# Folded weights with x, denominators ahead of value products, later context products, leaf parts on GpSimd, four raw up chunks in a two-layer decoder kernel on eight cores

**Profile.** The page is one execution under the profiler, slowest core; times in us unless marked ns, Lnnn a source line. Parts: engine busy times, 40 slices in busy tenths (PEclk is TensorE's granted clock), DMA queues, the critical chain, the costliest instruction groups (busy, mean ns, idle before and its releaser), DMA issues.

```text
span 48.6 us, 984 instructions; the slowest of 8 cores (44.6 to 48.6 us)
## 1 busy us (share of the span) xinstructions
PE 42.5 (87%) x362; PEld 32.4 (67%) x362; DVE 23.4 (48%) x67; ACT 18.9 (39%) x56; POOL 14.4 (30%) x40
## 2 busy tenths in 40 slices
PE   1999899999899999697999989999999999996300
PEld 1318666688667748686996434688899999993100
DVE  0001902395020282268998655554989695821200
ACT  0640250004469911346999423000080999025000
POOL 3870089800000000659000190034009099100000
PEclk9999999999999999999999999999999999999999
DMA  0447997399999989870000000000000000000010
GB/s 0 71 61 179 250 251 218 81 342 290 328 354 303 354 307 395 293 283 40 10 13 0 0 0 7 0 0 0 0 7 0 0 0 0 0 0 0 13 52 2
DMA packets 2028, 5.47 MB, mean 113 GB/s; under 512 B 607, under 2 KB 1383, under 8 KB 1767
## 3 DMA queue, kind: packets, MB, share of 16 engines
q1 hardware_dynamic: 1735, 5.28, 35.9%
q10 hardware_dynamic: 288, 0.13, 1.0%
HBM read 5.34 MB, written 0.07 MB: 111 GB/s over the span
## 4 chain that ended last, share of the span: by engine, by line
PE 80%; DVE 5%; ACT 4%; issue 3%; POOL 1%; DVEq 0%
PE bank L746 12%; PE bank L774 11%; PE bank L558 11%; PE bank L590 5%; PE bank L684 5%; PE bank L568 4%; PE bank L712 4%; PE bank L575 4%; PE bank L582 3%; PE bank L563 2%; PE bank L619 2%; PE bank L610 1%; PE bank L647 1%; ACT probT L316 1%; POOL rstd L233 1%
## 5 line engine op out<-in xcount | busy, mean ns | idle before, releaser
L558 PE MATMUL bank<-zero 128*128 128x128 f16 (+1 forms) x40 | 9.4, 350 | 1.0 <-DVE zero L396 1.0
L233 POOL TENSOR_TENSOR rstd<-ve,minushalf 128x1 f32<-128x1 f32 x3 | 1.7, 571 | 18.0 <-ACT square L328 10.1
L558 PEld LDWEIGHTS bank<-zero 128*128 128x128 f16 x40 | 4.1, 121 | 2.8 <-issue 1.5
L301 POOL TENSOR_TENSOR hid<-biased,taken 128x512 f32<-128x512 f32 x3 | 3.9, 1299 | 4.3 <-ACT biased L373 4.3
L373 ACT ACTIVATE biased<-bank,pc 128x128 f32<-128x128 f32 x8 | 2.3, 367 | 6.2 <-PE bank L746 6.2
L316 ACT ACTIVATE probT<-bank 120x512 f32<-120x512 f32 x4 | 2.3, 597 | 5.4 <-PE bank L582 5.4
L746 PE MATMUL bank<-x3nT,w_sb 128*128 128x128 f32 x32 | 4.2, 280 | 0.0
L746 PEld LDWEIGHTS bank<-x3nT,w_sb 128*128 128x128 f32 x32 | 3.8, 192 | 0.1
L774 PE MATMUL bank<-hid,w_sb 128*128 128x128 f32 x32 | 3.8, 277 | 0.0
L774 PEld LDWEIGHTS bank<-hid,w_sb 128*128 128x128 f32 x32 | 3.7, 192 | 0.0
L414 DVE TENSOR_REDUCE negmax<-bank 128x4 bf16<-128x480 f32 x4 | 2.4, 650 | 1.5 <-PE bank L568 1.5
(11 more groups left out here) (206 smaller groups left out, 86.0 us busy)
## 6 DMA issues: line engine op xcount, KB each, us to landing
w_sb<-in_w SPq DMA_DIRECT2D x2, 1536.0 KB, 14.5
down_sb<-in_down SPq DMA_DIRECT2D x1, 576.0 KB, 6.7
up_sb<-in_up SPq DMA_DIRECT2D x1, 576.0 KB, 8.0
pc<-in_packc SPq DMA_DIRECT2D x1, 301.5 KB, 4.3
pb<-in_packb SPq DMA_DIRECT2D x1, 193.0 KB, 3.7
leafb_sb<-in_leafb SPq DMA_DIRECT2D x1, 192.0 KB, 7.9
half_sb<-in_half SPq DMA_DIRECT2D x1, 96.0 KB, 8.8
px<-in_packx ACTq DMA_DIRECT2D x1, 64.5 KB, 1.8
```

Source lines behind the costliest of these rows:

```text
L301: pool.tensor_tensor(hid[:, 4 * g:4 * g + 4, :], biased[:, 4 * g:4 * g + 4, :], taken_of(g), ALU.mult).then_inc(s_hp, 1)
L558: pe.matmul(where[:, 0:cols], zero[:, :].broadcast_to([128, 128]), zero[:, :].broadcast_to([128, cols]), start=True, stop=True, skip_group ...
```

**Timings so far.**

- median of 3 runs (lowest, highest): 50.21 us (49.98, 50.41)
- the profiled execution: 50.58 us, of which the span of its slowest core is 48.6 us
- spans of the eight cores: 44.6 to 48.6 us
- chain of waits of core 4, share by engine: PE 80%, DVE 5%, ACT 4%, issue 3%
- busy share of the span, core 4: PE 87%, DVE 48%, ACT 39%, POOL 30%
- DMA: 5.47 MB, mean 113 GB/s

**Task.**

```python
x = x + L0_xattn(ctx, ctx, layernorm(x))      # 16 heads of 8, one 8x8 Wq, Wk, Wv for all heads, then Wo
x = x + L0_ffn(layernorm(x))                  # MoE: 2 shared experts, 16 routed (64 wide), top 4, exact gelu
x = x + L1_xattn(layernorm(x), ctx, mask)     # one head of 128, biased Wq Wk Wv Wo
x = x + L1_ffn(layernorm(x))                  # three tree-routed nets (q, k, v; 16 leaves of 64), then self-attention

def _layernorm(x, eps=1e-05): return (x - mean(x)) / sqrt(var(x) + eps)
# L0_ffn
probs = softmax(xt @ router_w.T); topk_p, topk_i = top_k(probs, 4)
act = gelu(up_r) * gate[:, :, None]           # gate: topk_p at the chosen experts, else 0
```

**Change tried.** Five things are changed.

1. Wq and Wk come with `packx` as 8 columns each, repeated over the 128 rows; the transfer `heads` is gone. DVE copies Wq into a row of 16 repeats (`wqrow`), and the fold is one product over 128 rows; the block mask holds 1/16 in place of 1. SP issues packk and x first and then waits for packx and packk; leafb and up0 move ahead of down0, the masks behind it. Memsets move from GpSimd to DVE; ctxpad moves behind the variance on DVE.
2. TensorE works all four `denominators` ahead of the `values`; the products of x with its bias move up between them, and fills go (40 to 21).
3. Context products move later: kT and vT behind L666, aK and cB behind the first spread of the MoE, C and V behind the last down product, vom into the second attention.
4. GpSimd makes the leaf parts in six passes (DVE and ACT had four).
5. `GELUS` is ((4, 6), (8, 9), (0, 4), (6, 8)): four raw chunks and not two. `x1nT` stands ahead of match_replace on DVE; `chosen` is a pass of its own, and GpSimd makes the sum's addends `lexp`.

The core of the diff:

```diff
-GELUS = ((2, 4), (8, 9), (0, 2), (4, 6), (6, 8))
+GELUS = ((4, 6), (8, 9), (0, 4), (6, 8))
...
-            sp.dma_start(heads[:, :], headw).then_inc(s_wh, 16)
             sp.dma_start(pk[:, :], packk).then_inc(s_pk, 16)
+            sp.dma_start(x_sb[:, :], x).then_inc(s_x, 16)
             sp.wait_ge(s_px, 16)
+            sp.wait_ge(s_pk, 16)
             sp.dma_start(pb[:, :], packb).then_inc(s_pb, 16)
             sp.dma_start(pc[:, :], packc).then_inc(s_pc, 16)
+            sp.dma_start(leafb_sb[:, :, :], leafb).then_inc(s_leafb, 16)
+            sp.dma_start(up0_sb[:, :], up0).then_inc(s_up0, 16)
             sp.dma_start(down0_sb[:, :, :], down0).then_inc(s_down0, 16)
             sp.dma_start(mask_sb[:, :], mask.broadcast_to([128, S2])).then_inc(s_mask, 16)
             sp.dma_start(maskT_sb[:, :], maskT).then_inc(s_maskT, 16)
-            sp.dma_start(up0_sb[:, :], up0).then_inc(s_up0, 16)
-            sp.dma_start(leafb_sb[:, :, :], leafb).then_inc(s_leafb, 16)
...
             act.dma_start(px[:, :], packx).then_inc(s_px, 16)
-            act.dma_start(x_sb[:, :], x).then_inc(s_x, 16)
...
             act.activation(tiny[:, 2:3], tiny[:, 0:1], ACT.Exp)
-            act.wait_ge(s_leaf, 2)
-            act.activation(lpart[1][:, :, :], lres[:, :, :], ACT.Copy).then_inc(s_leaf, 1)
+            act.wait_ge(s_mT, 2)
+            act.wait_ge(s_cp, 6)
+            act.activation(ccol[:, :], CTXP[0:S2, P_C:P_C + 1], ACT.Identity, scale=mscaleT[:, :], bias=mnegT[:, :]
+                           ).then_inc(s_ccol, 1)
+            act.activation(voT[:, :], CTXP[:, P_V:P_V + S2], ACT.Identity, bias=pc[:, C_BO:C_BO + 1]).then_inc(s_cpr, 1)
             act.wait_ge(s_xcTp, 1)
             act.activation(x2T[:, :], XT2[:, 0:T], ACT.Copy).then_inc(s_xcT, 1)
...
             dve.memset(zero[:, :], 0.0).then_inc(s_zero, 1)
-            dve.wait_ge(s_pk, 16)
-            dve.tensor_tensor(ctxpad[:, :, :], pk[:, None, CX_T:CX_T + S2].broadcast_to([D, PER, S2]),
-                              pk[:, CX_G:CX_G + PER, None].broadcast_to([D, PER, S2]), ALU.mult).then_inc(s_pad, 1)
+            dve.memset(onepad[:, :], 0.0).then_inc(s_zeros, 1)
+            dve.memset(vpad[:, :], 0.0).then_inc(s_zeros, 1)
+            dve.memset(minusid[:, :], 0.0).then_inc(s_zeros, 1)
+            dve.memset(ones[:, :], 1.0).then_inc(s_mid1, 1)
+            dve.memset(vom[:, DM:DM + 1], 1.0).then_inc(s_mid1, 1)
+            dve.wait_ge(s_px, 16)
+            dve.tensor_copy(wqrow[:, :, :], px[:, None, X_WQ:X_WQ + HD].broadcast_to([128, HEADS, HD])).then_inc(s_wq, 1)
...
             dve.tensor_scalar(ve0[:, :], mv[:, 1:2], EPS, None, ALU.add).then_inc(s_ln0, 1)
+            dve.wait_ge(s_pk, 16)
+            dve.tensor_tensor(ctxpad[:, :, :], pk[:, None, CX_T:CX_T + S2].broadcast_to([D, PER, S2]),
+                              pk[:, CX_G:CX_G + PER, None].broadcast_to([D, PER, S2]), ALU.mult).then_inc(s_pad, 1)
...
-            warm(6)
-            pe.wait_ge(s_wh, 16)
-            pe.matmul(FOLD[:, 0:D], heads[:, 0:D], heads[:, None, D:D + HD].broadcast_to([HD, HEADS, HD]), start=True, stop=True
-                      ).then_inc(s_fold, 1)
-            warm(2, cols=128)
-            pe.wait_ge(s_px, 16)
+            warm(4)
+            pe.wait_ge(s_wq, 1)
+            pe.matmul(FOLD[:, 0:D], wqrow[:, :, :].rearrange("p h e -> p (h e)"),
+                      px[:, None, X_WK:X_WK + HD].broadcast_to([128, HEADS, HD]), start=True, stop=True).then_inc(s_fold, 1)
             pe.wait_ge(s_cen, 2)
             pe.matmul(XC0[:, 0:T], cen[:, 0:D], px[:, X_T:X_T + T], start=True, stop=True).then_inc(s_xc0p, 1)
-            warm(3, cols=128)
+            warm(5, cols=128)
...
             pe.matmul(S1T[0:S2, 0:T], aKm[:, :], xnT[2][:, :], start=True, stop=False)
-            warm(1)
```

More of the change, by code:

```diff
@@ L54, with build @@
 C_END = C_B1 + NETS * CH
-P_K, P_B, P_C, P_V, P_M = 0, 120, 240, 248, 376
+P_C, P_V, P_M = 0, 128, 256
 H_END = NETS * 128
-def build(nc: bass.Bass, x, headw, packx, packk, packb, packc, half, mask, maskT, up0, down0, w1, w2, leafb, out):
+def build(nc: bass.Bass, x, packx, packk, packb, packc, half, mask, maskT, up0, down0, w1, w2, leafb, out):
     stack = ExitStack()
@@ L283, in _ @@
             pool.tensor_scalar(mneg[:, :], mask_sb[:, :], -NEG, NEG, ALU.mult, ALU.add).then_inc(s_mk, 1)
+            rstd_of(1)
+            pool.wait_ge(s_linv, 1)
+            pool.tensor_scalar(lexp[:, :], linv[:, :], -0.5, None, ALU.add).then_inc(s_lexp, 1)
             pool.wait_ge(s_cpr, 5)
@@ L463, in _ @@
             dve.tensor_copy(x1s[:, :], X1[:, 1:DM + 1]).then_inc(s_x1s, 1)
[L465 to L469 removed]
+            dve.wait_ge(s_lexp, 1)
+            dve.tensor_reduce(lsum[:, :], lexp[:, :], AX.X, ALU.add).then_inc(s_lsum, 1)
+            dve.wait_ge(s_lsum, 1)
+            dve.reciprocal(lrec[:, :], lsum[:, :]).then_inc(s_lrec, 1)
             dve.wait_ge(s_lrec, 1)
@@ L660, in _ @@
             pe.matmul(X1[:, 1:DM + 1], xb[:, :], cen[:, :], start=False, stop=False, skip_group_check=True)
-            pe.matmul(XT1[:, 0:T], cen[:, 0:D], xb[:, :], start=True, stop=False, skip_group_check=True)
-            warm(4, WARM0, 128)
+            less_max(2)
+            pe.wait_ge(s_pb, 16)
+            pe.matmul(CVO_P[:, 0:D], pb[:, B_WO:B_WO + 128], pb[:, B_WV:B_WV + 128], start=True, stop=True).then_inc(s_cvop, 1)
+            less_max(3)
+            denominators(1)
+            denominators(2)
@@ new lines, in _ @@
+            pe.wait_ge(s_cvoT, 1)
+            pe.matmul(CVO_P[:, 128:128 + DM], cvoT[:, :], cen[:, :], start=True, stop=True).then_inc(s_cvop, 1)
+            pe.matmul(XT1[:, 0:T], cen[:, 0:D], xb[:, :], start=True, stop=False, skip_group_check=True)
+            denominators(3)
+            pe.wait_ge(s_vp, 1)
+            for j in range(GROUPS):
+                values(j)
+            pe.wait_ge(s_cvoc, 1)
+            pe.wait_ge(s_pc, 16)
+            pe.matmul(CVO_P[:, 256:256 + D], pc[:, C_AQ:C_AQ + 128], cen[:, 0:D], start=True, stop=True).then_inc(s_aqp, 1)
@@ L675, in _ @@
-            pe.matmul(CTXP[:, P_V:P_V + S2], pc[:, C_AO:C_AO + 128], vT1[:, :], start=True, stop=True).then_inc(s_cp, 1)
             def moe_up(i, src):
@@ L870, in _layout @@
     for b in range(CORES):
-        packx = np.concatenate([f["x"][b].T, f["L0_xattn_bo"][:, None]], axis=1)
+        packx = np.concatenate([f["x"][b].T, f["L0_xattn_Wq"][rows % HD], f["L0_xattn_Wk"][rows % HD],
+                                f["L0_xattn_bo"][:, None]], axis=1)
         packk = np.concatenate([f["ctx_1024"][b].T, which], axis=1)
@@ L876, in _layout @@
         packb[0:S2, B_CTX:B_P0] = f["ctx_1024"][b]
-        own = {"x": np.ascontiguousarray(f["x"][b]), "headw": headw, "packx": np.ascontiguousarray(packx), "packk": np.ascontiguousarray(packk), "packb": packb,
+        own = {"x": np.ascontiguousarray(f["x"][b]), "packx": np.ascontiguousarray(packx), "packk": np.ascontiguousarray(packk), "packb": packb,
                "mask": np.ascontiguousarray(f["mask_BxS2_bk0"][b][None]),
@@ L881, in _layout @@
     return cores
-ORDER = ("x", "headw", "packx", "packk", "packb", "packc", "half", "mask", "maskT", "up0", "down0", "w1", "w2", "leafb")
+ORDER = ("x", "packx", "packk", "packb", "packc", "half", "mask", "maskT", "up0", "down0", "w1", "w2", "leafb")
 def kernel(**inputs):
```

179 lines of the change are left out of this document (77 added, 102 removed).

**Estimate beforehand.** The prediction took the slowest core as the bound, its chain mostly on TensorE and long at the lower clock. Gains of 0.8 + 1.4 + 0 + 0.1 = 2.3 us took the median from 50.21 to 47.9 us (46.8 to 49.3).

**Outcome.** Change in run time: -6.6%.

| | before | after |
|---|---|---|
| median, beside each other (lowest, highest; 4 runs each) | 50.31 us (49.98, 50.47) | 47.11 us (46.57, 47.99) |
| ratio, 95% interval | | 0.934 [0.923, 0.944] |
| profiled execution, span of its slowest core | 50.58, 48.6 us | 47.22, 45.5 us |
| spans of the eight cores | 44.6 to 48.6 us | 43.9 to 45.5 us |

The account below looks back on a forecast made before the run.

Parts of the forecast that it names:

- A: Fold and start, up to the scores: gain 0.8 us (0.3 to 1.0), fold starting at 3.2 and scores about 6.5.
- B: Scores to first exponential: 0 us, the clock rising as long behind the scores as before.
- C: First exponential to product of onT, denominators ahead of values: 7.20 becomes 5.79, gain 1.4 us (1.1 to 1.75).
- D: MoE, product of onT to x2: 0 us (0.4 either way); x1nT 0.64 sooner, given back by 512-wide passes.
- E: Second attention and GpSimd's leaf parts: together a gain of 0.1 us.
- The zero for GpSimd: Leaf and mask passes ahead of rstd1: cost 0, ending at 15.4 with slack 2 us, leafb landing by 8.5.
- The rival of late leaf parts: Leafb landing about 13.3 delays rstd1 by 2.6 us: 50.5 us, or 52.7; cost from a 10.6 landing; chance 0.05.
- in time for both engines: Mask transfers, now behind down0, land by 13.3 or so, where leafb stood: cost 0.
- The clock rival: Fewer fills and TensorE waits in the MoE let the clock fall to 1.2 GHz: 49.1 to 49.6 us, chance 0.13.
- The port rival: At the start, GpSimd's rstd0 waits behind VectorE's ctxpad: 0.2 us lost, 48.1 us, chance 0.17.

Follow-up runs that it names:

- e5: Kernel before with only the new start (folded weights with x, first transfers' order, memsets, ctxpad, start fills): 49.05 us, ratio 0.965.
- e6: Changed kernel without the two times five fills between fold and scores: 47.47 us, ratio 0.943 to the kernel before.
- e11: e10 with one more fill of 512 columns and two of 128 ahead of the fold: 45.12 us, ratio 0.889 to the kernel before.
- e1: Changed kernel with each group's values put back behind its denominators: 47.20 to 52.68 us, no interval; first exponential to product of onT 6.22 or 6.23.
- e3: Changed kernel with the Gelu groups put back to two raw chunks: 46.56 us, ratio 0.936 to the kernel before.
- e2: Changed kernel with the leaf parts given back from GpSimd to VectorE and ScalarE: 47.70 us, ratio 0.954 to the kernel before.
- e8: Changed kernel with two raw chunks, leafb ahead of packc and XT1's x product behind the values: 46.67 us, ratio 0.922 to the kernel before.
- e9: Changed kernel with ctxpad formed on VectorE ahead of the fold's masked copy: 47.12 us, no interval.
- e7: The changed kernel itself, run again beside e5 and e6: 46.69 us, ratio 0.925 to the kernel before.
- e12: e10 with ctxpad formed ahead of the fold's masked copy on VectorE: 45.70 us, ratio 0.915 to the kernel before.
- e10: e8 with mask and maskT issued ahead of up0 and down0: 46.22 us, ratio 0.921 to the kernel before.

**Why the prediction was right, and where it missed.**

**A, fold and start.** The steps held, the sizes not: packx, with two transfers issued beside it, landed at 3.1 to 3.2 and not at 2.85, so the fold stands at 3.40 to 3.78 (3.2 foreseen) and the scores at 6.57 to 6.96 (6.5). Before, they stood at 6.10 to 7.75. From core 4 to core 3 that is 0.33 us and not 0.8, and the cores that were earliest before gained nothing.

**B, from scores to first exponential: the step that failed.** "I let the clock rise as long behind the scores as now; then the slow core pays the same", so the term stood at zero. Before, five of eight cores had the first exponential behind 10.5 us, in the changed kernel one. From scores to it core 4 paid 4.34 before (core 3, later, 4.15), the late core 3.99 and 3.64 in the two profiles after. A core can still pay 4.34 (e5), but the work ahead of the scores sets how many do, and e6 and e11 show that in both directions. A and B together gave 1.3 to 2.3 us (e5) where the sum had 0.8: this, with C, is why the time is below the forecast. That the pair of cores in the table gives 0.68, near the 0.8, is luck: 0.33 from A and 0.35 from B, and against core 3 of before 0.80 and 0.16.

**C.** 5.61 and not 5.79: the 0.2 us are those by which the last exponential now starts nearer to the first (2.56 behind it; I left it at 2.78). Run e1 shows that 0.62 of the stage's 1.59 belongs to the values' place.

**D.** The net was 0.12 where I had 0, by the mechanism I gave: `x1nT` sooner, given back by passes of 512 columns. The near hit is in part luck, as two sizes cancel: `x1nT` came at 2.69 and not 2.46, and the scaled raw part 1.05 behind it and not 1.5. Run e3 prices the two sides: 0.94 gained, 0.82 lost.

**E.** 0.19 for 0.1. The zero for GpSimd was wrong at both ends: the passes are worth 0.43 (e2), and the slack of 2 us was gone on core 2, where leafb landed at 10.0. The rival of late leaf parts had its cost begin with a landing of 10.6. On core 2 a landing of 10.0 cost 0.78, so by estimate the cost began at about 9.2: on a core whose clock rises early rstd1 is asked for earlier than on the slow core that I reckoned with. The masks behind down0 "in time for both engines" failed on core 7 (maskT at 16.88), and in e8 (18.0).

**The clock rival** did not come in the changed kernel: the granted clock is 1.00 from 12 to 42 us on all eight cores. Its price was too narrow by its own terms: ten products at 0.1 to 0.2 us each are 1 to 2 us, 48.9 to 49.9 and not 49.1 to 49.6. Where the clock did fall, in e8, the stretch from `x1nT` to `x2` grew by 1.52.

**The port rival.** rstd0 did wait beside ctxpad, 0.27 us of the 0.4 that were left of ctxpad, and the scores lost 0.05 (e9), not 0.2. The Trainium skill, page "SBUF — State Buffer", section "Who interferes with whom", has the later of the two stand still until the other is done. The trace agrees on the two that collide. If all of rstd0's 0.56 us had run behind ctxpad, it would have ended at 6.63 on core 3; it ended at 6.49, so it did not stand still for all of that time.

**What to carry to other kernels.**

Ahead of a chain's slow first stage, fill TensorE without a gap from the first us on and look at every core for when the clock rises: ten products of zeros between fold and scores were worth 0.8 us here (e6 to e7), three more ahead of the fold another 0.6 by the medians (e12 to e11, which differ in ctxpad's place too). What an engine's list holds ahead of a small, urgent step (masks, leaf passes) must be there on the slowest transfer of eight cores, not on the usual one. Put a sum that divides ahead of the products that it divides, and price the width of a pass against the products it saves: four raw chunks bought 0.18 us for 0.82.

**What was not expected of the hardware.**

The 64 KB output took 1.56 us on most cores and up to 3.1 on single ones, in 12 of the 14 profiles here, at a time when the core moves nothing else. Cores with the same list and scores within 0.05 us (e10: 6.56 to 6.60) had their first exponential anywhere from 8.99 to 10.09. On core 5 the scores took 1.15 us, so the clock rose near their start at 6.57; on core 4 they took 1.98, so it rose at their end, 8.5, or later. The Trainium skill, page "TensorE: Matmul & The Clock Gate", section "Part 1: The HAM clock gate (the "warmup" mystery)", says that the moment of the rise moves by half a us either way from run to run; here it moves by nearly 2 us, between cores of one execution.
